# Layer 0's shared, convolution and routed stages as engine loops, with two Toeplitz buffers

**Profiler page.** The page is one execution under the profiler, slowest core; times in us unless marked ns, Lnnn a source line. Parts: engine busy times, 40 slices in busy tenths (PEclk is TensorE's granted clock), DMA queues, the critical chain, the costliest instruction groups (busy, mean ns, idle before and its releaser), DMA issues. The chain is left out here.

```text
span 1277.5 us, 27194 instructions
## 1 busy us (share of the span) xinstructions
PE 1083.2 (85%) x9107; PEld 644.5 (50%) x9107; DVE 786.9 (62%) x1485; ACT 611.9 (48%) x1083; POOL 371.7 (29%) x491
## 2 busy tenths in 40 slices
PE   5596599978499999859789999999985799998596
PEld 2274499835145555436535555554452355555342
DVE  8840156336578888414666666667664688886355
ACT  4621244426066666512265565556541466666364
POOL 2377266610244444450040000000000244444102
PEclk9598699989589999969889999999986799999798
DMA  9579446258122332520000000000054223321002
GB/s 298 165 229 341 140 121 189 62 141 285 54 83 85 91 99 77 148 70 1 1 1 1 1 0 0 0 0 0 0 176 139 83 82 94 91 83 51 1 1 66
DMA packets 163130, 113.28 MB, mean 89 GB/s; under 512 B 16223, under 2 KB 156131, under 8 KB 162546
## 3 DMA queue, kind: packets, MB, share of 16 engines
q1 hardware_dynamic: 158738, 103.41, 26.9%
q0 software_dynamic: 4320, 8.93, 2.0%
HBM read 72.25 MB, written 36.30 MB: 85 GB/s over the span
## 5 line engine op out<-in xcount | busy, mean ns | idle before, releaser
L1526 DVE TENSOR_REDUCE at_mx<-banks 128x12 f32<-128x1536 f32 x128 | 225.1, 1759 | 82.7 <-PE banks L1394 80.0
L1510 ACT ACTIVATE at_p<-banks 128x512 f32<-128x512 f32 x384 | 213.9, 592 | 80.0 <-PE banks L1403 79.4
L1360 POOL TENSOR_SCALAR_AFFINE_SELECT at_p<-at_p 128x512 f32<-128x512 f32 x256 | 162.3, 635 | 259.6 <-ACT at_p L1510 256.9
L1403 PE MATMUL banks<-at_qbl,at_kst 128*128 128x512 f16 x384 | 129.9, 391 | 17.0 <-ACT at_p L1510 15.4
L1351 POOL COPY at_va<-v_all 128x256 f32 (+1 forms) x32 | 12.7, 397 | 311.7 <-PEq L1377 311.7
L1756 PE MATMUL banks<-f_h_hi,w_hi_h 128*128 128x512 f16 x256 | 97.0, 379 | 0.0
L1757 PE MATMUL banks<-f_h_lo,w_hi_h 128*128 128x512 f16 x256 | 97.0, 379 | 0.0
L1758 PE MATMUL banks<-f_h_hi,w_lo_h 128*128 128x512 f16 x256 | 97.0, 379 | 0.0
L1413 PE MATMUL banks<-at_p,at_va 128*32 128x256 f32 x1024 | 85.4, 394 | 6.7 <-POOL at_p L1360 2.2
L477 POOL DMA_INDIRECT expert_outs<-ex_x_lo,rows_back_to x71 | 71.9, 1013 | 55.2 <-ACT ex_x_lo L574 32.6
L1394 PE MATMUL banks<-mask_qk,ident 128*128 128x256 f16 x512 | 86.9, 297 | 0.0
(11 more groups left out here) (385 smaller groups left out, 2311.2 us busy)
## 6 DMA issues: line engine op xcount, KB each, us to landing
gate_up_then_toeplitz<-kernel_padded SPq DMA_DIRECT2D x11, 1024.0 KB, 8.2
at_qst<-at_q_stacked SPq DMA_DIRECT2D x32, 256.0 KB, 2.9
at_ksc<-at_k_stacked SPq DMA_DIRECT2D x32, 256.0 KB, 3.3
at_kst<-at_k_stacked SPq DMA_DIRECT2D x32, 256.0 KB, 2.8
at_qbl<-at_q_stacked SPq DMA_DIRECT2D x128, 64.0 KB, 1.9
ssm_powers<-kernel_padded SPq DMA_DIRECT2D x5, 1024.0 KB
expert_rows<-ex_h_sb SPq DMA_DIRECT2D x1, 5112.0 KB, 15.7
ssm_powers<-expert_rows SPq DMA_DIRECT2D x17, 260.0 KB
```

Source lines behind the costliest of these rows:

```text
L1360: pool.affine_select(out=blk, in_=blk, compare_op=ALU.is_ge, fill=0.0, base=0, pattern=[[0, 4], [1, P]], channel_multiplier=-1).then_inc(p ...
L1403: pe.matmul(o, kst[m][:, g, kt * P:kt * P + P], qbl[m][:, g, :, qt * P:qt * P + P], start=True, stop=True).then_inc(t_mm, 1)
L1510: act.activation(dst, k.ps[:, T_B[(g * 3 + n) % 2], :].rearrange("p (j q) -> p j q", j=4), ACT.Exp, scale=scale).then_inc(p_ready, 1)
L1526: dve.tensor_reduce(mx[:, :, g * 4:g * 4 + 4].rearrange("p n j -> p j n"), k.ps[:, 0:4, 0:3 * P].rearrange("p j (n t) -> p j n t", t=P), A ...
```

**Starting point.**

| what | value |
|---|---|
| time, median of 3 runs (range) | 1282.39 us (1279.14 to 1283.64) |
| profiled execution, its own time | 1279.21 us |
| span of that execution | 1277.5 us |
| TensorE / VectorE / ScalarE / GpSimd busy | 85% / 62% / 48% / 29% |
| instructions in the span | 27194 |
| mean granted TensorE clock | 0.914 of full speed |
| Toeplitz loads: issue to landing, median | 8.2 us (11 loads of 1 MB into the shared buffers) |

**Reference program.**

```python
def step(h, u):                                   # per time step, xn = layernorm(x)
    h = dA * h + dB * u[..., None]
    return h, jnp.einsum('dn,bdn->bd', C_param, h) + D_param * u
x = residual + jnp.einsum('btd,ed->bte', y, W_out) + b_out
...
def swiglu(x, wg, wu, wd): return jax.nn.silu(x @ wg) * (x @ wu) @ wd
out = swiglu(xf, sWg, sWu, sWd)                   # shared expert
for e in range(8):                                # w is zero but for a token's two experts
    out = out + w[:, e:e+1] * swiglu(xf, Wg[e], Wu[e], Wd[e])
```

**Patch.** Chunks, steps and quads become loops on each engine, with the first and last ones peeled off. A loop's body holds two chunks or steps, or four quads; semaphore counts and addresses come from the loop's counter. Two of the three Toeplitz buffers stay; the routed rows' buffers (four now instead of three) take the place of the third. VectorE copies a step's columns of u to fixed places. The hidden buffer has two parts instead of three, the last quad is filled up to four blocks (72 in all), the result's projection is spread over 16 quads, and the fetch of expert columns covers three quads and is repeated for every two.

```diff
-BLOCKS = (2 * TOKENS + NE * (P - 1)) // P
-QUADS = -(-BLOCKS // TPC)
+QUADS = -(-((2 * TOKENS + NE * (P - 1)) // P) // TPC)
+BLOCKS = QUADS * TPC
-XR, YR = 3, 4
+XR, YR = 4, 4
...
-    toe = [a.rearrange("p (c t) -> p c t", c=CH) for a in (powers_then_rows[:], shared[:, 0:CH * SEQ],
-                                                          shared[:, CH * SEQ:2 * CH * SEQ])]
+    toe = [a.rearrange("p (c t) -> p c t", c=CH) for a in (powers_then_toeplitz[:], shared[:, 0:CH * SEQ])]
...  sync engine
-            for s in range(STEPS):
-                if s + 3 < STEPS - 1:
-                    toeplitz(s + 3)
-                if s == STEPS - 3:
-                    toeplitz(STEPS - 1)
-                store_y(s)
+            with sp.Fori(0, STEPS // 2 - 1) as i:
+                for m in range(2):
+                    sp.wait_ge(c_mm, i * 2 + m + 1)
+                    toeplitz((i + 1, m))
+                    store_y((i, m))
+            for m in range(2):
+                store_y((STEPS // 2 - 1, m))
...
             load_y(0)
+            load_y(1)
...  VectorE
+            def take(step):
+                a, m = step
+                if not isinstance(a, int):
+                    dve.wait_ge(c_mm, a * 2 + m - 1)
+                for n, half in enumerate(u):
+                    dve.tensor_copy(u_now[:, m, n], half[:, :, sl(a * (2 * CH) + m * CH, CH)].rearrange("p b c -> p c b")
+                                    ).then_inc(u_taken, 1)
...  TensorE
-            for c in range(NCH):
-                gate_up(c)
-                if c == 1:
-                    pe.wait_ge(wds_in, 16)
-                if c:
-                    down(c - 1)
-                if c >= 2:
-                    convolve(c - 2)
-            down(NCH - 1)
-            for s in range(NCH - 2, STEPS):
-                convolve(s)
+            with pe.Fori(0, NCH // 2 - 1) as i:
+                for m in range(2):
+                    gate_up(i * 2 + m + 2)
+                    shared_down((i + m, 1 - m))
+                    convolve((i, m))
+            shared_down((NCH // 2 - 1, 1))
+            with pe.Fori(0, (STEPS - NCH) // 2 + 1) as i:
+                for m in range(2):
+                    convolve((i + NCH // 2 - 1, m))
...
-            for q in range(QUADS):
-                if q % AHEAD == 0:
-                    _, columns = nc.values_load_multi_w_load_instructions(
-                        expert_map[0:1].rearrange("p b i -> p (b i)")[:, q * TPC * IT:min((q + AHEAD) * TPC, BLOCKS) * IT],
...
+            turn_rows((0, 0))
+            beta_sums()
+            own, = columns_of(0, 1)
+            pe.wait_ge(q_lo, 1)
+            gate_up_rows((0, 0), own, 0)
+            turn_rows((0, 1))
+            beta_out()
+            gate_up_rows((0, 0), own, 1)
+            pe.wait_ge(bias_ready, 1)
+            with pe.Fori(0, (QUADS - 2) // 4) as j:
+                w0, w1, w2 = columns_of(j * 4, 3)
+                routed((j, 1), w1, (j, 2), (j, 0), w0)
+                routed((j, 2), w2, (j, 3), (j, 1), w1)
+                project_out((j, 0))
+                w2, w3, w4 = columns_of(j * 4 + 2, 3)
+                routed((j, 3), w3, (j + 1, 0), (j, 2), w2)
+                routed((j + 1, 0), w4, (j + 1, 1), (j, 3), w3)
+                project_out((j, 1))
+            last, own = columns_of(QUADS - 2, 2)
+            routed(of_four(QUADS - 1), own, None, of_four(QUADS - 2), last)
+            routed_down(of_four(QUADS - 1), own)
```

More of the change, by code:

```diff
@@ L168, in layer0 @@
     sb = lambda name, shape, dt=F32: k.sb(name, shape, dt, ctx=ctx)
-    shared = sb("gate_up_then_toeplitz", [P, 2 * (NE + 1) * INTER])
+    shared = sb("gate_up_then_rows", [P, 2 * (NE + 1) * INTER])
     wg = {n: shared[:, m * (NE + 1) * INTER:(m + 1) * (NE + 1) * INTER] for m, n in enumerate("gu")}
@@ L246, in layer0 @@
     hi_done, lo_done = k.sem("ex_xh"), k.sem("ex_xl")
-    u_ready, x_copied = k.sem("conv_u"), k.sem("x_copied")
-    t_in = [k.sem(f"conv_toeplitz{m}") for m in range(3)]
+    u_ready, u_taken, x_copied = k.sem("conv_u"), k.sem("conv_u_taken"), k.sem("x_copied")
+    t_in = [k.sem(f"conv_toeplitz{m}") for m in range(2)]
     rows_back, folded = k.sem("kernel_rows_back"), k.sem("W_out_folded")
@@ L274, in zt, with chunk @@
         return z[:, t, 0:DM]
[L276 to L290, removed]
+    def chunk(c):
+        return sl(c * CHUNK, CHUNK)
     with nc.Block() as block:
@@ L352, in store_y, with toeplitz @@
+            def toeplitz(step):
+                a, m = step
+                sp.dma_start(toe[m].unsqueeze(1), lagged[sl(a * 2 + m, 1)].rearrange("s p c t -> p s c t")).then_inc(t_in[m], 16)
+            def store_y(step):
+                a, m = step
+                sp.wait_ge(y_copied, a * 2 + m + 3)
                 for j in range(4):
-                    sp.dma_start(yv[s, j], ysb[32 * j:32 * j + BATCH, s % 2]).then_inc(y_stored[s % 2], 16)
+                    sp.dma_start(yv[sl(a * 2 + m, 1), j].rearrange("s b g t -> (s b) g t"),
+                                 ysb[32 * j:32 * j + BATCH, m]).then_inc(y_stored[m], 16)
@@ L390, in _ @@
             for q in range(QUADS):
-                c = out_chunk(q + 1)
-                if c:
-                    load_y(c)
                 if q + XR < QUADS:
                     load_rows(q + XR)
+                if q >= 3 and q % 2 and q // 2 + 1 < NCH:
+                    load_y(q // 2 + 1)
                 for dst, from_dram in late[q:q + 1]:
@@ L403, in _ @@
             for m in range(YR):
-                sp.wait_ge(out_sent[m], sum(blocks(q) for q in range(m, QUADS, YR)) * 16)
+                sp.wait_ge(out_sent[m], len(range(m, QUADS, YR)) * TPC * 16)
             for c in range(NCH):
@@ L472, in _, with send_outs @@
                                                 z[:, t, :], None).then_inc(rows_sent[m], 16)
-            for q in range(QUADS):
[L474 to L479, removed]
+            def send_outs(quad):
+                a, r = quad
+                pool.wait_ge(ids_done, a * 4 + r + 1)
+                pool.wait_ge(out_copied, a * 4 + r + 3)
+                pool.sem_inc(send_turn, 1)
+                for b in range(TPC):
+                    pool.indirect_dma_start(rows_out, bass.IndirectOffsetOnAxis(ap=ids[:, r, b:b + 1], axis=0),
+                                            ysc[:, r, b, :], None, bounds_check=2 * TOKENS - 1,
+                                            oob_is_err=False).then_inc(out_sent[r], 16)
+            with pool.Fori(0, QUADS // 4) as j:
+                for r in range(4):
+                    send_outs((j, r))
+            for q in range(QUADS // 4 * 4, QUADS):
+                send_outs(of_four(q))
         @block.scalar
         def _(act):
+            act.sem_inc(y_copied, 2)
+            act.sem_inc(out_copied, 2)
             def copy_turned(c):
@@ L538, in _, with copy_y @@
                 act.activation(kn[:, half, :], k.ps[:, KB[half], 0:SEQ], ACT.Copy).then_inc(k_copied, 1)
[L540 to L546, removed]
+            def copy_y(step):
+                a, m = step
+                act.wait_ge(c_mm, a * 2 + m + 1)
+                if not isinstance(a, int) or a >= 1:
+                    act.wait_ge(y_stored[m], a * 64)
                 bank = k.ps[:, CB[m], :]
@@ L550, in copy_y, with silus @@
                 act.activation(ysb[:, m], back, ACT.Copy).then_inc(y_copied, 1)
+            def silus(c):
+                for it in range(IT):
+                    silu(c * IT + it, it)
             high_parts(1)
-            for c in range(NCH):
[L554 to L575, removed]
-                ins.then_inc(out_copied, 1)
@@ L578, in _ @@
[L578 to L586, removed]
+            silus(0)
+            second_norm(range(TILES // 2, TILES))
+            silus(1)
+            act.wait_ge(slots_ready, 2)
+            for c in (2, 3):
+                silus(c)
+                copy_y(of_two(c - 2))
@@ new lines, in _, with rows_high @@
+            with act.Fori(0, NCH // 2 - 2) as i:
+                for m in range(2):
+                    silus(i * 2 + m + 4)
+                    copy_y((i + 1, m))
+            with act.Fori(0, (STEPS - NCH) // 2 + 1) as i:
+                for m in range(2):
+                    copy_y((i + NCH // 2 - 1, m))
+            def rows_high(quad):
+                a, r = quad
+                act.wait_ge(q_turned, a * 4 + r + 1)
+                if not isinstance(a, int) or a * 4 + r:
+                    act.wait_ge(up_mm, a * 8 + (NCH + r - 1) * IT)
+                act.activation(xqh[:, r % 2], k.ps[:, ROWS_B, :], ACT.Copy).then_inc(q_hi, 1)
@@ new lines, in copy_out, with quad_silus @@
+            def copy_out(quad):
+                a, r = quad
+                act.wait_ge(down_mm, a * 4 + NCH + r + 1)
+                if not isinstance(a, int) or a:
+                    act.wait_ge(out_sent[r], a * (TPC * 16))
+                for b in range(TPC):
```

(247 more changed lines are left out.)

117 lines of the change are left out of this document (52 added, 65 removed).

**After the run.** New time over old: 1.0108, so slower.

The changed kernel takes 1295.16 us (median of ten runs, 1293.21 to 1299.78), the kernel before 1282.78 us beside it: ratio 1.0108, 95% interval 1.0088 to 1.0128, or about 14 us slower by the ratio and 12.4 us by the medians.

The account below looks back on a forecast made before the run. Toeplitz loads into two buffers were to bound the first layer's convolution tail, and TensorE's sequencer work to lengthen its busy routed quads: 6 + 2 + 1.5 - 0.7, about +9 us, giving 1291 us, range 1282 to 1302.

Parts of the forecast that it names:

- 6 us up to the first routed product: First layer's path to the routed rows' loads: slower convolution steps and one block less in hand, put at 6 us.
- 2.8 us in the routed quads (2 + 1.5 - 0.7): Routed quads on TensorE: four more fetches 2 us, 72nd block 1.5, less 0.7 for sums moved ahead of quad 0.
- The tail's pace: Convolution steps after the last shared chunk: two buffers cycle in 9.5 us, 4.75 a step against 4.3; 3.5 us over eight.
- the start with one block less in hand: Start of the convolution's tail: one Toeplitz block fewer already loaded, costing another 3 to 4 us.
- The fetches of expert columns: Routed quads on TensorE: ten fetches instead of six, adding about 2 us.
- Branches: Loop branches on the engines: taken as hidden, no time added.
- The copies of u: VectorE's copies of u for the convolution steps: taken as hidden, no time added.
- The added block: End of the routed quads: the 72nd block adds about 1.5 us.
- The 0.7 us given back: Routed quads: the sums moved ahead of quad 0 save 0.7 us.
- The way to the other side: Convolution's tail: loads land in 6.5 us, steps stay 4.3 us, branches and fetches hide: 1281 us; chance of faster 0.10.

**Why the prediction held, and where its sum did not.**

The forecast was 9 us slower; 12.4 us was measured, and the main cause is the one it named: with two Toeplitz buffers instead of three, the tail of the convolution takes 43.5 us instead of 34.1. Put alone into the old kernel, two buffers made that tail 44.7 us and the kernel 0.46% slower (0.26 to 0.66); put back to three in the changed kernel, the tail fell to 34.3 us and the time from 1295.16 to 1287.42 us. Writing out TensorE's routed quads as well, with a fetch of expert columns for every three, brought it to 1283.25 us, equal to the kernel before within its interval (0.09% below to 0.28% above). The sum's parts were less good than its total: the forecast had 6 us up to the first routed product and 2.8 us in the routed quads (2 + 1.5 - 0.7), and the traces have 4.9 and 7.65 us (116.13 against 108.48).

Point by point:

- **The tail's pace was sized slightly low.** The forecast took 7.5 us for a load, 1.5 for a step and 0.5 for the issue: 4.75 us a step. The loads for steps 7 to 14 took 6.4 to 7.8 us to their use, 7.2 on average, so that term was not too small. Step and next issue were: 2.5 us on average instead of 2.0, and 3.0 in one of the two buffers, where half of a step's first products shows 1.08 us instead of 0.65. The forecast itself gave a step 1.5 to 3 us and took the low end. The granted clock over the tail was 0.76 of full speed, and 0.78 before the change: after waits of 3 to 5 us some steps ran at the lower level of 1.2 GHz in both kernels. The pace was 5.0 us. For the start with one block less in hand the forecast had 3 to 4 us; from step 6 to step 8 it is 8.4 us after and 4.0 before, so 4.4. Together 9.4, where the forecast put 6.
- **A gain was missed.** The loops also reorder VectorE, so that the first shared products no longer wait for 4.6 us of weight splitting; the first convolution step comes 4.4 us earlier. This order alone, in the old kernel, was worth 0.20% (0.05 to 0.35), because the row scatters, whose last is issued at 136 us, hold the routed rows until 139.5 us. In the changed kernel it pays for part of the longer tail (not tried alone there): the tail is 9.4 us longer, but the first routed product comes only 4.9 us later. That this is close to the 6 us put down is luck, two errors that cancel.
- **The fetches of expert columns were mis-sized.** Four more fetches were put at 2 us, from TensorE's idle time at the routed products that the profile puts to "issue" (a wait for nothing that it shows), 2.5 us for six. Alone in the old kernel, those four lengthened the routed stretch by 5.4 us in its trace, 1.4 each; the time, 0.18% up (-0.03 to 0.40), allows that but does not show it. The better row was the pace: turns 6.9 us apart with a fetch and 5.9 without, or the weight loads' 6.9 us of idle time. Matmul ends are modelled, so the gaps that a sequencer leaves can hide in rows that look busy.
- **The loop's entry was not counted.** From the first routed product to the turn of quad 2 it took 9.35 us, 6.80 before, with 2.06 us of idle time put to issue where the loop begins and its first fetch stands; with TensorE's quads written out it was 7.21. The 2.1 us between the last and the first of these numbers hold one of the four added fetches.
- **Branches were taken as hidden, and are not wholly so.** Two quads across a loop's end took 12.82 us, inside the body 12.25: about 0.55 us for each of three returns. The Trainium skill, Advanced Engine Details and Errata, section Control Flow Timing, gives a compare-and-branch about 108 ns; the trace has five times that for a loop's end, with whatever else stands there. The copies of u, also taken as hidden, were: what the convolution's products wait for is Toeplitz loads and, for 1.0 us, ScalarE.
- **The added block and the rest.** From the turn of the last quad to its end it takes 13.3 us instead of 10.8. A fetch and a projection now lie there too; with the quads written out the fetch is not there and it takes 12.4, so block and projection together cost 1.6 us, where the forecast had 1.5 for the block alone. The 0.7 us given back has the right size: the sums' first products, 0.66 us in quad 1 before, now stand ahead of the first routed product. Fetches 5.4, the rest of the loop's entry 0.7, returns 1.7, block and projection 1.6, less 0.7, make 8.7 us, where 7.65 was measured; the parts come from different traces, and no run separates them all.
- **The way to the other side did not come**: it had every load landing in 6.5 us because fewer are in flight. Those for steps 7 to 9 took 6.4 to 6.7 us, but the later ones 7.4 and more, and the steps were slower than it assumed, so the pace could not stay at 4.3 us.

What the times leave open: two buffers cost 3 to 8 us in the old kernel by its interval and about 9 in the changed one by the difference of two ratios. The intervals overlap, and the runs do not say whether the sizes differ.

**What to carry to other kernels.**

Where a stage waits for loads, a buffer's cycle is load, use and next issue, and the pace is that cycle divided by the number of buffers: follow each buffer through the timeline before taking one away. Turning straight code into loops also changes the order of instructions, what is fetched ahead, and what is repeated at a body's edge; cost each by its own rows, by the distance between like instructions rather than by idle time. And look for the next floor behind a gain: here an earlier tail was worth 2 us until the scatters were done.

**What the runs showed of the hardware.**

- In the tail a 1 MB Toeplitz load through the sync engine's queue took 5.9 to 9.1 us to its use with three buffers (7.7 on average), 6.4 to 7.8 with two in the changed kernel (7.2) and 6.0 to 9.1 with two in the old kernel (7.4). One buffer less made a load little quicker: the DMA engines were 1.00, 0.96 and 0.92 busy there, and moved 338, 297 and 288 GB/s. The Trainium skill, DMA: Bandwidth & Descriptors, section "Anatomy of one DMA — SWDGE (gpsimd) path", fits 2.0 us plus bytes at 436 GB/s, an estimate of 4.4 us here; that fit is for the other path, and the quickest Toeplitz load whose landing the traces show took 5.6 us.
- GpSimd's 64 row scatters are issued mostly 1.26 us apart, however the rest runs: in all eight traces the first goes out between 50.2 and 51.2 us and the last between 135.3 and 137.1 us, with two buffers or three.
- In both kernels with TensorE's quads written out behind loops, TensorE stops for 3.2 and 3.45 us after the same fetch, for quads 12 to 14. In the old straight-line kernel the turns there are 6.6 us apart, and with ten fetches, the one for quads 12 to 14 among them, 7.9. What holds TensorE was not tried.
